# Idle tensors as extra load buffers, and four semaphores for the stores, in a layer-norm / masked-linear / LoRA-FFN kernel

**Trace summary.** One profiled execution on the slowest core, in us unless ns is written; L12 is line 12 of the kernel. 1 busy time (PEld: TensorE's weight loads), 2 busy tenths in 40 slices (PEclk: granted clock), 3 DMA queues, 4 the chain that ended last, 5 costly groups with the idle time before them and its releaser, 6 DMA issues.

```text
span 1716.0 us, 26395 instructions; the slowest of 8 cores (1694.2 to 1716.0 us)
## 1 busy us (share of the span) xinstructions
PE 1098.2 (64%) x9240; PEld 870.0 (51%) x9240; DVE 627.6 (37%) x933; ACT 317.9 (19%) x1121; POOL 36.2 (2%) x72
## 2 busy tenths in 40 slices
PE   1222059889899898994221123999999999998000
PEld 0111037767777776773110012777777777776000
DVE  3665264645555555525555454000000000004323
ACT  2221002112122121222111111222222222222000
POOL 0000000000000000000000000000000000000000
PEclk9999999999999999997555555999999999999555
DMA  4333846686767867522423841223423423420777
GB/s 131 123 123 86 190 142 154 168 193 167 203 163 178 200 174 186 139 52 74 172 98 147 187 156 49 50 50 67 82 50 68 81 50 69 81 50 1 245 259 280
DMA packets 39999, 220.44 MB, mean 128 GB/s; under 512 B 4850, under 2 KB 4866, under 8 KB 21442
## 3 DMA queue, kind: packets, MB, share of 16 engines
q0 software_dynamic: 9488, 67.68, 22.2%
q10 hardware_dynamic: 11664, 83.89, 13.4%
q1 hardware_dynamic: 18722, 67.18, 12.4%
HBM read 252.86 MB, written 33.55 MB: 167 GB/s over the span
## 4 chain that ended last, share of the span: by engine, by line
PE 48%; DMA 23%; DVE 17%; issue 8%; ACT 2%; DVEq 1%; ACTq 1%; SPq 0%
PE pm L364 41%; DMA mring<-mw 12%; PE pt L204 4%; DVE psj_i L293 3%; DVE wmb L336 2%; DMA xst<-x 2%; DMA wmb<-xmid 2%; DMA xst<-xmid 2%; DVE sums_h L244 2%; DMA xmid<-xst 2%; PE pm L378 2%; DVE xbst L509 1%; DVE xbst L259 1%; DMA y<-xst 1%; DMA y<-wmb 1%
## 5 line engine op out<-in xcount | busy, mean ns | idle before, releaser
L364 PE MATMUL pm<-wmb,fm 128*128 128x256 bf16 x8192 | 953.5, 275 | 48.2 <-DVE wmb L336 10.1
L364 PEld LDWEIGHTS pm<-wmb,fm 128*128 128x128 bf16 x8192 | 791.7, 99 | 187.5 <-issue 90.0
L384 ACT ACTIVATE mo<-pm 128x256 bf16<-128x256 f32 x256 | 98.3, 384 | 871.2 <-PE pm L371 486.3
L204 PE MATMUL pt<-identb,xbst 128*128 128x128 bf16 x512 | 74.8, 299 | 283.5 <-DVE xbst L509 147.3
L293 DVE TENSOR_REDUCE psj_i<-mring 128x32 int32<-128x1024 int32 x128 | 156.1, 1220 | 225.0 <-DMA mring<-mw 218.8
L204 PEld LDWEIGHTS pt<-identb,xbst 128*128 128x128 bf16 x512 | 44.3, 126 | 313.1 <-issue 313.0
L176 DVE TENSOR_REDUCE st_d<-acc_s 128x1 f32<-128x16 f32 x8 | 1.4, 170 | 490.0 <-ACT junk L391 489.3
L336 DVE TENSOR_TENSOR wmb<-wmb,bmpj 128x4096 bf16<-128x4096 bf16 x32 | 141.6, 4425 | 15.4 <-DMA wmb<-bw 12.3
L391 ACT ACTIVATE junk<-pm 128x256 bf16<-128x256 f32 x256 | 98.3, 384 | 23.8 <-ACT mo L384 0.4
L208 DVE COPY fm<-pt 128x512 bf16<-128x512 bf16 x128 | 54.3, 425 | 52.0 <-PE pt L204 51.8
L310 PE MATMUL pk<-psj_bf,gmatb 128*128 128x256 bf16 x16 | 5.0, 310 | 84.4 <-DVE psj_bf L304 83.4
(11 more groups left out here) (105 smaller groups left out, 335.3 us busy)
## 6 DMA issues: line engine op xcount, KB each, us to landing
mring<-mw SPq DMA_DIRECT2D x128, 512.0 KB, 5.2
wmb<-bw POOLq DMA_DIRECT2D x32, 1024.0 KB, 10.0
wmb<-bu POOLq DMA_DIRECT2D x32, 1024.0 KB, 7.7
xst<-x ACTq DMA_DIRECT2D x20, 1024.0 KB, 5.4
wmb<-x ACTq DMA_DIRECT2D x12, 1024.0 KB, 5.4
xmid<-xst ACTq DMA_DIRECT2D x10, 1024.0 KB, 3.9
xst<-xmid ACTq DMA_DIRECT2D x8, 1024.0 KB, 7.9
y<-xst ACTq DMA_DIRECT2D x8, 1024.0 KB, 5.0
```

Of the source, the lines that this page charges most:

```text
L204: return e.transpose(slot[0:128, u * 128:(u + 1) * 128], xbst[:, kc * 128:(kc + 1) * 128], identb[:, :])
L364: return e.matmul(bank[0:128, 0:NS], fm[:, k * 1024 + i * 128:k * 1024 + i * 128 + 128], wmb[j % 2][:, k * NS:(k + 1) * NS], start=(k == 0 ...
L384: return e.activation(out=mo[:, i * 4096 + j * NS:i * 4096 + (j + 1) * NS], in_=bank[0:128, 0:NS], func=AF.Identity, accum_out=acc_s[:, i ...
```

**Timings so far.**

- time, median of 2 runs: 1717.39 us (1715.06 to 1719.72)
- the profiled execution's own time: 1717.56 us
- its span (slowest core; all cores 1694.2 to 1716.0): 1716.0 us
- busy: PE / DVE / ACT: 64% / 37% / 19%
- chain that ended last: PE / DMA / DVE / issue: 48% / 23% / 17% / 8%
- chain by line: mask pieces (`mring<-mw`): 12%
- ACT square of a half chunk in p4 (L496), mean: 1910 ns
- DVE add of a half chunk in p6 (L617), mean: 2292 ns
- DMA engines in the last three of 40 slices of the span: 7 tenths busy; 245, 259, 280 GB/s
- granted clock, mean of the core: 0.872

**Computes.**

```python
x = x + _layernorm(attn(_layernorm(x)))       # x: 8192 tokens x 4096, f32
x = x + _layernorm(ffn(_layernorm(x)))

def attn(data):                                # block-masked linear, 32x32 blocks
    bm = mask.reshape(Nb, 32, Kb, 32).sum(axis=(1, 3)) > 0
    w = weight * expand(bm)                    # 4096 x 4096
    return einsum('bsk,nk->bsn', data, w) + bias

def ffn(x):                                    # linear plus the LoRA of the best of 4 experts
    one_hot = one_hot(argmax(x @ gate_w.T + expert_bias), 4)
    z = einsum('nh,erh->ner', x, lora_A)       # rank 8
    d = einsum('ner,ehr->neh', z, lora_B)
    return x @ W_up.T + einsum('neh,ne->nh', d, one_hot)
```

**Change tried.** Stores go round four semaphores `dO0` to `dO3`. In p2 the chunks use eight buffers in place of two pairs: chunks 0 to 3 the four quarters of `mo`, 4 and 5 the two `wmb`, 6 `xst`, 7 the first quarter of `mo` again, each half with one of eight semaphores; the explicit wait of a load for an earlier chunk is left only for chunk 7. The bias transfer, which stands before the first weight transfers on GpSimd's queue, now waits for chunk 6 (its row in `xst`) and not for chunk 7; the first two weight tiles wait for chunks 4 and 5. The first writes into `mo` in phase 3 wait for p2's readers. In p6 chunks 2 to 5 use the quarters of `fm`, free after the last FFN product, and 6 and 7 use `xst` and `wmb` again.

```diff
-                          "dX2", "dX3", "dO", "dE", "dB", "sT", "sV", "sA")}
+                          "dX2", "dX3", "dO0", "dO1", "dO2", "dO3",
+                          "dE", "dB", "sT", "sV", "sA")}
+        def store_sem():
+            n = "dO%d" % (_store_ctr[0] % 4)
+            _store_ctr[0] += 1
+            return n
...
-        p2_pairs = [xslots, w1slots]
-        pmap2 = [(c % 2) if c < TC - 2 else 0 for c in range(TC)]
+        def moq(c):
+            return [(mof[:, c * 4096:c * 4096 + HALF], None),
+                    (mof[:, c * 4096 + HALF:(c + 1) * 4096], None)]
+        p2_slotmap = {0: moq(0), 1: moq(1), 2: moq(2), 3: moq(3),
+                      4: w0slots, 5: w1slots, 6: xslots, 7: moq(0)}
+        p2_sems = ["dX0", "dX1", "dX2", "dX3", "dO0", "dO1", "dO2", "dO3"]
         for c in range(TC):
...
-                w = [apply_tok.get(pv2), sqh_tok.get((pv2, h))]
+                semn = slots[h][1] or p2_sems[(2 * c + h) % 8]
+                w = ([apply_tok[0], sqh_tok[(0, h)]] if c == 7 else [])
...
-                t_q = E("scalar", fq, waits=[t_d, apply_tok.get(pv2)], inc="sA")
+                t_q = E("scalar", fq, waits=[t_d, apply_tok.get(c - 2)], inc="sA")
...
         t_bias = E("gpsimd", lambda e: e.dma_start(out=bias_v[0:1, :], in_=i_bias[0:1, :]),
-                   waits=[apply_tok[TC - 1], xdma_tok[(TC - 1, 0)],
-                          sqh_tok[(TC - 1, 0)]], inc="dB", amt=16)
-        rec_weight_casts(0, i_bw)
+                   waits=[apply_tok[6], xdma_tok[(6, 0)],
+                          sqh_tok[(6, 0)]], inc="dB", amt=16)
+        wmb0_p2_free = [apply_tok[4], sqh_tok[(4, 0)], sqh_tok[(4, 1)],
+                        xdma_tok[(4, 0)], xdma_tok[(4, 1)]]
+        rec_weight_casts(0, i_bw, extra_waits=wmb0_p2_free)
...
             rec_mains(j, phase=3, t_bias=t_bias,
+                      mo_free=mo_guard if j == 0 else None,
...
                 xm_tok[(i, h)] = E("scalar", lambda e, i=i, h=h, ap_slot=slots[h][0]: e.dma_start(
                     out=d_xmid[i * 128:(i + 1) * 128, h * HALF:(h + 1) * HALF], in_=ap_slot),
-                    waits=[trh[h]], inc="dO", amt=16)
+                    waits=[trh[h]], inc=store_sem(), amt=16)
...
-        pmap6 = [i % 2 for i in range(TC)]
-        pairs6 = [xslots, w0slots]
+        ffn_last = main_tok[(JN - 1, TC - 1)]
+        p6_slotmap = {0: xslots, 1: w0slots, 2: fmq(0), 3: fmq(1),
+                      4: fmq(2), 5: fmq(3), 6: xslots, 7: w0slots}
...
+            elif i in (6, 7):
+                pv = i - 6
+                xw = {h: [ap6[pv], y_tok[(pv, h)]] for h in range(2)}
             else:
-                xw = {h: [ap6[pv], y_tok[(pv, h)]] for h in range(2)}
+                xw = {h: [ffn_last] for h in range(2)}
...
                 y_tok[(i, h)] = E("scalar", lambda e, i=i, h=h, ap_slot=slots[h][0]: e.dma_start(
                     out=o_y[i * 128:(i + 1) * 128, h * HALF:(h + 1) * HALF], in_=ap_slot),
-                    waits=[tos[h]], inc="dO", amt=16)
+                    waits=[tos[h]], inc=store_sem(), amt=16)
```

More of the change, by code:

```diff
@@ L133, in build_program @@
         wmb1f = wmb[1][:, :].bitcast(F32)
+        mof = mo[:, :].bitcast(F32)
+        fmf = fm[:, :].bitcast(F32)
         xslots = [(xst[0][:, :], "dX0"), (xst[1][:, :], "dX1")]
@@ L139, in build_program @@
         E = rec.emit
+        _store_ctr = [0]
+        def store_sem():
+            n = "dO%d" % (_store_ctr[0] % 4)
+            _store_ctr[0] += 1
+            return n
         E("sync", lambda e: e.dma_start(out=identb[:, :], in_=i_id[:, :]), inc="dC", amt=16)
@@ L220, in build_program @@
         tr_done = {}
-        p2_pairs = [xslots, w1slots]
-        pmap2 = [(c % 2) if c < TC - 2 else 0 for c in range(TC)]
-        prev_same2 = {}
-        _lu = {}
-        for c in range(TC):
[L226 to L232, removed]
+        def moq(c):
[4 more added lines that the diff above has]
+        p2_sems = ["dX0", "dX1", "dX2", "dX3", "dO0", "dO1", "dO2", "dO3"]
+        for c in range(TC):
+            slots = p2_slotmap[c]
+            sk = "a" if c % 2 == 0 else "b"
+            pr = c % 2
             half_toks = []
             for h in range(2):
-                ap_slot, semn = slots[h]
+                ap_slot = slots[h][0]
+                semn = slots[h][1] or p2_sems[(2 * c + h) % 8]
                 sl = pr * 2 + h
-                w = [apply_tok.get(pv2), sqh_tok.get((pv2, h))]
+                w = ([apply_tok[0], sqh_tok[(0, h)]] if c == 7 else [])
                 def fd(e, c=c, h=h, ap_slot=ap_slot):
@@ L269, in build_program, with p2_guard @@
         fm_ready = tr_done[TC - 1][-1]
+        def p2_guard(i):
+            cs = [i // 2] + ([7] if i // 2 == 0 else [])
+            g = []
+            for c in cs:
+                g += [apply_tok[c], sqh_tok[(c, 0)], sqh_tok[(c, 1)],
+                      xdma_tok[(c, 0)], xdma_tok[(c, 1)]]
+            return g
+        mo_guard = {i: p2_guard(i) for i in range(TC)}
         seg_tok = {}
@@ L386, in fe1 @@
                                         accum_out=acc_s[:, i * 16 + j:i * 16 + j + 1])
-                E("scalar", fe1, waits=[t_m,
-                                        mo_free[i] if mo_free else None,
-                                        acc_free[i] if acc_free else None], inc="sA")
+                mw = mo_free[i] if mo_free else None
+                mw = mw if isinstance(mw, list) else [mw]
+                E("scalar", fe1, waits=[t_m, acc_free[i] if acc_free else None] + mw,
+                  inc="sA")
                 def fe2(e, j=j, i=i, bank=bank):
@@ L401, in build_program @@
         t_bias = E("gpsimd", lambda e: e.dma_start(out=bias_v[0:1, :], in_=i_bias[0:1, :]),
-                   waits=[apply_tok[TC - 1], xdma_tok[(TC - 1, 0)],
-                          sqh_tok[(TC - 1, 0)]], inc="dB", amt=16)
-        rec_weight_casts(0, i_bw)
+                   waits=[apply_tok[6], xdma_tok[(6, 0)],
[3 more added lines that the diff above has]
+        rec_weight_casts(0, i_bw, extra_waits=wmb0_p2_free)
         rec_mask_tt_half(0, 0); rec_mask_tt_half(0, 1)
[L406 to L409, removed]
+        wmb1_p2_free = [apply_tok[5], sqh_tok[(5, 0)], sqh_tok[(5, 1)],
+                        xdma_tok[(5, 0)], xdma_tok[(5, 1)]]
         acc_read = {}
@@ L591, in build_program, with fmq, fdx @@
         ap6 = {}
-        pmap6 = [i % 2 for i in range(TC)]
-        pairs6 = [xslots, w0slots]
-        for i in range(TC):
[L595 to L604, removed]
+        ffn_last = main_tok[(JN - 1, TC - 1)]
+        def fmq(k):
+            return [(fmf[:, k * 4096:k * 4096 + HALF], None),
+                    (fmf[:, k * 4096 + HALF:(k + 1) * 4096], None)]
+        p6_slotmap = {0: xslots, 1: w0slots, 2: fmq(0), 3: fmq(1),
+                      4: fmq(2), 5: fmq(3), 6: xslots, 7: w0slots}
+        p6_sems = ["dX0", "dX1", "dX2", "dX3"]
+        for i in range(TC):
+            slots = p6_slotmap[i]
+            if i == 0:
+                xw = {h: [apply4_tok[TC - 1], sq4_tok[TC - 1], xm_tok[(TC - 1, h)]]
+                      for h in range(2)}
+            elif i == 1:
+                xw = {h: [main_tok[(JN - 2, TC - 1)], apply4_tok[last_w0], sq4_tok[last_w0],
+                          xm_tok[(last_w0, h)]] for h in range(2)}
+            elif i in (6, 7):
+                pv = i - 6
+                xw = {h: [ap6[pv], y_tok[(pv, h)]] for h in range(2)}
             else:
-                xw = {h: [ap6[pv], y_tok[(pv, h)]] for h in range(2)}
+                xw = {h: [ffn_last] for h in range(2)}
             td = {}
             for h in range(2):
-                def fdx(e, i=i, h=h, ap_slot=slots[h][0]):
+                ap_slot = slots[h][0]
+                semn = slots[h][1] or p6_sems[(2 * i + h) % 4]
+                def fdx(e, i=i, h=h, ap_slot=ap_slot):
                     return e.dma_start(out=ap_slot,
@@ L612, in build_program @@
                 td[h] = E("scalar", fdx, waits=xw[h] + [xm_tok[(i, h)]],
-                          inc=slots[h][1], amt=16)
+                          inc=semn, amt=16)
             t_tmp = tmp6_tok[i]
@@ L621, in build_program @@
                     out=o_y[i * 128:(i + 1) * 128, h * HALF:(h + 1) * HALF], in_=ap_slot),
-                    waits=[tos[h]], inc="dO", amt=16)
+                    waits=[tos[h]], inc=store_sem(), amt=16)
                 y_toks.append(y_tok[(i, h)])
             ap6[i] = tos[1]
-        final_dA = y_toks[-1][1]
+        final_os = {}
+        for tok in list(xm_tok.values()) + y_toks:
+            sname = tok[0]
+            final_os[sname] = max(final_os.get(sname, 0), tok[1])
         with nc.Block() as blk:
@@ L641, in body @@
                     if ename == "sync":
-                        eng.wait_ge(sems["dO"], final_dA)
+                        for sname, v in sorted(final_os.items()):
+                            eng.wait_ge(sems[sname], v)
                 return body
```

**Predicted.** The prediction took chains of ScalarE issuing a DMA and waiting for it as the limit, with no engine full. Savings of 10 + 17 + 13 = 40 us off 1717.4 us gave 1677 us, range 1657 to 1702 us.

**Effect.** Faster: a run takes 2.5% less time than it did.

The changed kernel took 1668.47 us (median) against 1717.14 us: ratio 0.9745, 95% interval 0.9707 to 0.9783. The profiled execution of it was one of its longer ones, 1679.38 us with a span of 1677.8 us.

The account below looks back on a forecast made before the run.

Parts of the forecast that it names:

- The three waits: First, middle and last stage: ScalarE issues a DMA and waits before going on; shortening this saves 10, 17 and 13 us.
- new buffers alone do not make the loads earlier: First stage: loads stand on ScalarE's queue between squares and square roots, so only the last chunk's load gains.
- The first stage, 10 us forecast: Layer norm and transposes of x: earlier last chunk's load and earlier first weight transfers, together 10 us.
- The early load: First stage: last chunk's load, issued 4.2 us after the square root before it because of a shared buffer, comes earlier.
- The term of the weights: First stage: weight transfers start a chunk earlier, colliding more with the last chunk's loads than mask pieces; net 6 us.
- The middle stage, 17 us forecast: A chunk's second store no longer waits for the first to land: 1.9 us in each of eight chunks, 17 us altogether.
- one long landing: Middle stage: one store landing of 10.78 us could give more, raising the saving from 15 to 17 us.
- The last stage, 13 us forecast: Two store issues took 5.92 us, ending after the second add; shortening saves 1.6 us in each of eight chunks, 13 us.
- half of the ideal 3.4 us per chunk: Last stage: ideally some 3.4 us per chunk saved; only half counted, 1.6 us, as stores and loads run together.
- The reason given for a loss: Last stage: two stores and two loads run together, where DMA engines already show 7 tenths and 245 to 280 GB/s.
- The way to a slower kernel: Overlapped transfers cost 3.2 us per last-stage chunk (26 us), early weights 10 us; near 1736 us; slower by over 2%: 0.05.

**Why the prediction was right, and where its terms were off.**

The prediction said 1677 us, 40 us less, by three removed or shortened waits; the kernel took 1668.47 us against 1717.14 us, 48.7 us less, ratio 0.9745. The three waits were the right ones; the sizes of two were too low, and the third's sum came out by two errors that cancel. The profiled executions of the kernel before and of the changed kernel differ by 41.1 us (means over the cores), which is near 40 only because the last stage was slow in that one execution of the changed kernel. In a second one the difference is 48.2 us: 15.0 in the start, 17.5 in the middle stage, 16.2 in the last.

**The main cause** is that stores no longer share one semaphore. The kernel's recorder makes each DMA wait for the landing of the one before it on its semaphore, and that wait stands on ScalarE's queue, ahead of the squares of the middle stage and the loads of the last. With the four store semaphores alone, on the old buffers and the old order of transfers, the kernel took 1677.02 us against 1710.58 us (ratio 0.9812): 34 us by the medians, most of the gain. The middle stage fell from 258.7 to 241.1 us and the last from 123.2 to 106.3 us, both as means over the cores, 34.5 us together. The second cause is the earlier start of the weight transfers: alone it gave a ratio of 0.9938, 9.6 us by the medians. The new buffers alone gave 0.9982 with an interval that holds 1 (0.9954 to 1.0009). The product, 0.9812 x 0.9938 x 0.9982 = 0.9734, is the change's ratio within its interval.

The Trainium skill (DMA: Bandwidth & Descriptors, section "Why a DMA increments its semaphore by 16 and not by 1") says that two DMAs in flight on one semaphore can satisfy a wait before the first has landed, and advises one semaphore for each slot in flight, not one for each stream. By that rule the recorder's wait is needed with one semaphore, and more semaphores are the way to be rid of it. The traces show the price of the wait (between the two stores of a chunk of the middle stage, the median over all cores was 3.95 us before and 2.62 us after); no run here has two DMAs in flight on one semaphore.

**That new buffers alone do not make the loads earlier** held. The loads stand on ScalarE's queue behind work that needs the chunk before. With buffers alone the last stage took 122.6 us against 123.2 us; in the changed kernel, giving the last stage its two old pairs back left it at 105.6 us against 107.0 us. With the loads of that stage moved to SyncE's queue, eight were issued over 40.00 us ahead of the stores and the stage fell to 101.9 us, which shows that the order of issue had held them. How much of that the new buffers give is open, as the loads were not run there with the old ones.

**The first stage, 10 us forecast** (4 from the last chunk's load, 6 from weights that no longer hit the mask pieces): 14.2 us came (15.0 us in the second profiled execution), and the split was wrong. The early load was real, 4.3 us with the buffers alone, but it was lost in the changed kernel: the weights now fall on it, its second half took 10.13 us, and the first mask sum came at 163.5 us against 163.3 us. The term of the weights was mis-sized. From first mask sum to first matmul it was worth 14.4 us; net of the later first mask sum it was 12.6 us alone, (71.1 - 55.3) - 3.2, and 9.3 us in the changed kernel, where the buffers alone had brought the first matmul 4.9 us forward. The forecast had looked at one slowed mask piece. There were two on every core's chain: on the slowest core's the second and third took 13.83 and 11.50 us before, and 4.72 and 3.50 us on that of the changed kernel, while the first did not gain (6.46 and 7.62 us).

**The middle stage, 17 us forecast:** 17.5 us. The mechanism was as forecast, and all of the gain lies in the interval between the two stores of a chunk: its eight values sum to 38.4 us per core before and 21.0 us after. The sum came out partly by luck. The forecast took 1.9 us for each of eight chunks, 15 us, from a landing of 4.38 us; most intervals were 3.9 to 4.0 us, and seven chunks gave 10.4 us. It added 2 us for one long landing; that one came on every core, in the sixth chunk, and gave 7.0 us.

**The last stage, 13 us forecast:** 10.4 us in the first profiled execution of the changed kernel (112.8 us against 123.2 us), 16.2 us in the second (107.0 us), 16.9 us with the semaphores alone. The step that was off is that half of the ideal 3.4 us per chunk would be lost to stores and loads running together; about 2.1 us per chunk (16.9 / 8) were kept in the better executions. The reason given for a loss, that stores and loads share the DMA engines, fits what came with the loads on SyncE's queue: the DMA engines were 96% busy at 326 GB/s on the slowest core, and the stage was only 4.4 us shorter than with the semaphores alone.

The Trainium skill (HBM Reference, section "Specifications (TRN2)") gives two cores that share an HBM domain about 358 GB/s each. The stage's 33.55 MB (16.78 MB read and as much written) would take an estimated 94 us by that page; the measured 101.9 us lies above it, and no run here shows a core alone.

**The way to a slower kernel** (overlapping transfers stretch the last stage by 3.2 us per chunk and the early weights cost 10 us) did not come. The last stage became shorter in every run with four semaphores. The collision of the weights is real, but it moved from two mask pieces to the last chunk's load, where it cost 4.5 us (first mask sum at 163.5 us against 159.0 us with the buffers alone).

**What to carry to other kernels.**

Before adding buffers, read what the issuing engine's queue waits for: here a DMA that stood behind the landing of another on the same semaphore, or a load that stood behind a store, was issued no earlier for a free buffer; the semaphores gave three quarters of the gain (0.0188 of 0.0255) and the buffers nothing clear of noise. Look for bulk transfers that meet a chain of small ones: here it was worth moving them to where they meet one chunk's load, even at that load's cost. Before the order of issue is freed as well, look at the busy share of the DMA engines: here it was 82% on the slowest core in the last stage of the changed kernel's second profile, and freeing the order took 5 us off.

**What the runs showed of the hardware that was not expected.**

With loads on SyncE's queue and stores on ScalarE's, the last stage became 5 us shorter while a store's median time from issue to landing in that stage (by buffer, slowest core) grew to between 13.0 and 18.9 us; it was 4.2 to 5.1 us in the second profile of the changed kernel. A longer time from issue to landing did not mean a longer stage here, where the DMA engines were 96% busy.

The same program's last stage differed by 5.8 us between two profiled executions (112.8 and 107.0 us, means over eight cores), with the load-to-load time on some cores at 15 us in one and at 13 us in the other; no trace here names the cause.

A store of the middle stage and the mask pieces took two to four times as long where GpSimd's weight transfers were in flight beside them: 10.78 us against 4.38 us, and 13.83 us against 3.4 to 3.7 us. For the mask pieces the runs show the cause, since their times fell in every run with the weights moved and in none without; for the store it is only the coincidence.
